# Slot attention: the three convolution operations of a step at three places of VectorE's program

**Trace summary.** How to read it: one execution, slowest core, us unless ns; L and a number is a source line. 1 busy time by engine, 2 the same in 40 slices (tenths; PEclk the granted TensorE clock), 3 DMA queues, 4 the chain that set the end, 5 groups by cost and what they waited for, 6 DMA issues and landing times. The chain is left out here.

```text
span 2124.5 us, 26989 instructions
## 1 busy us (share of the span) xinstructions
PE 1681.3 (79%) x8688; PEld 1275.1 (60%) x8688; DVE 1285.5 (61%) x3038; ACT 817.3 (38%) x1752; POOL 561.9 (26%) x725
## 2 busy tenths in 40 slices
PE   6358887877877878878788777779899968779998
PEld 2126666766666666666566667557566634765665
DVE  4366778767877877867877785234443322554442
ACT  3444454444444535535444443254221113222221
POOL 0154246336426515614623641021000000000000
PEclk9678998988988988988888898889899979889999
DMA  1600001000000000000000000361000010000000
GB/s 52 212 20 3 28 18 28 18 16 27 18 26 18 18 28 18 21 22 18 27 16 18 27 8 11 99 186 60 0 1 0 0 35 0 1 1 0 1 0 20
DMA packets 63902, 59.66 MB, mean 28 GB/s; under 512 B 12513, under 2 KB 58146, under 8 KB 62498
## 3 DMA queue, kind: packets, MB, share of 16 engines
q1 hardware_dynamic: 63778, 58.34, 9.1%
HBM read 40.50 MB, written 17.83 MB: 27 GB/s over the span
## 5 line engine op out<-in xcount | busy, mean ns | idle before, releaser
L492 PE MATMUL gsa_UR<-const,gsa_PT 128*128 128x128 f32 x736 | 150.7, 383 | 229.8 <-DVE gsa_PT L734 229.7
L641 DVE SCALAR_TENSOR_TENSOR gsa_raw<-gsa_pieceT,gsa_taps,gsa_raw 128x1022 f32<-128x1022 f32 (+2 forms) x192 | 278.1, 1448 | 18.6 <-ACT gsa_raw L537 14.0
L390 PE MATMUL gsa_V<-hT,gsa_weights 128*128 128x512 f32 x512 | 241.0, 615 | 49.5 <-DMA gsa_weights<-in_L_attn_a_Ww 27.4
L492 PEld LDWEIGHTS gsa_UR<-const,gsa_PT 128*128 128x128 f32 x736 | 127.8, 200 | 241.2 <-DVE gsa_PT L734 241.2
L1297 PE MATMUL ffn_ps_up<-w_up,ffn_hc 128*128 128x512 f32 x512 | 236.4, 606 | 0.0
L608 ACT ACTIVATE gsa_a<-gsa_UR,gsa_bias 128x128 f32<-128x128 f32 x128 | 45.9, 363 | 411.3 <-DVE gsa_bias L751 411.3
L390 PEld LDWEIGHTS gsa_V<-hT,gsa_weights 128*128 128x128 f32 x512 | 96.2, 198 | 151.8 <-issue 134.5
L819 POOL TENSOR_TENSOR gsa_F<-gsa_sum 128x512 f32<-128x512 f32 x32 | 36.7, 1146 | 475.5 <-DVE gsa_sum L697 475.5
L1297 PEld LDWEIGHTS ffn_ps_up<-w_up,ffn_hc 128*128 128x128 f32 x512 | 94.1, 194 | 100.2 <-issue 100.2
L1363 ACT ACTIVATE ffn_tg<-ffn_ps_up 128x512 f32<-128x512 f32 x64 | 38.2, 597 | 298.1 <-PE ffn_ps_up L1297 298.1
L1440 DVE SCALAR_TENSOR_TENSOR ffn_sg<-ffn_tg,ffn_ps_up 128x512 f32<-128x512 f32 x64 | 44.0, 687 | 143.0 <-ACT ffn_tg L1363 143.0
(11 more groups left out here) (266 smaller groups left out, 3956.4 us busy)
## 6 DMA issues: line engine op xcount, KB each, us to landing
n_scratch<-decay_n SPq DMA_DIRECT2D x16, 512.0 KB, 4.9
gsa_sum<-n_scratch SPq DMA_DIRECT2D x16, 512.0 KB, 3.8
o_scratch<-gsa_o SPq DMA_DIRECT2D x64, 128.0 KB, 2.0
gate_o<-o_scratch SPq DMA_DIRECT2D x8, 1024.0 KB, 5.4
gsa_weights<-in_L_attn_a_Wq SPq DMA_DIRECT2D x16, 128.0 KB, 2.4
gsa_weights<-in_L_attn_a_Wk SPq DMA_DIRECT2D x16, 128.0 KB, 2.4
gsa_weights<-in_L_attn_a_Wv SPq DMA_DIRECT2D x16, 128.0 KB, 2.5
gsa_weights<-in_L_attn_a_Ww SPq DMA_DIRECT2D x16, 128.0 KB, 2.4
```

Of the source, the lines that this page charges most:

```text
L390: last = nc.tensor.matmul(V[:, x], weights[:, hp, names.index(order[p]), k, :], hT[:, k, x * T:(x + 1) * T], start=k == 0, stop=k == KC - 1)
L492: last = nc.tensor.matmul(UR[:, 0, b, :], PT[:, x, b, :], ident, is_transpose=True, start=x == 0, stop=x == parts - 1)
L641: nc.vector.scalar_tensor_tensor(raw[:, p % 2, :, back:T], pieceT[:, p % 2, :, 0:T - back], taps[:, hp, j, KW - 1 - back:KW - back], raw[: ...
```

**Starting point.**

| | us | |
|---|---|---|
| median time of 3 runs | 2140.22 | |
| profiled execution, its own time | 2126.33 | |
| its span in the profile | 2124.5 | |
| TensorE busy | 1681.3 | 79% |
| VectorE busy | 1285.5 | 61% |
| ScalarE busy | 817.3 | 38% |
| GpSimd busy | 561.9 | 26% |
| in the stretch 150 to 1270 us (slot attention): VectorE busy | 863.34 of 1120.00 | |
| in the same stretch: TensorE busy, granted clock 0.88 | 873.21 of 1120.00 | |

**Reference program.**

```python
def short_conv(x, w):                       # KW = 4 taps
    K = w.shape[1]
    xp = jnp.pad(x, ((0, 0), (K - 1, 0), (0, 0)))
    t = x.shape[1]
    y = sum((xp[:, i:i + t] * w[:, i] for i in range(K)))
    return jax.nn.silu(y)

def step(carry, xs):                        # scanned over the positions
    Sk, Sv = carry
    q_t, k_t, v_t, w_t, g_t, b_t = xs
    gt = jnp.exp(g_t)
    bw = b_t[:, :, None] * w_t
    Sk = Sk * gt[:, :, None, :] + k_t[..., :, None] * bw[:, :, None, :]
    Sv = Sv * gt[..., None] + bw[..., None] * v_t[:, :, None, :]
    s = jnp.einsum('bhd,bhdm->bhm', q_t, Sk) * SCALE
    a = jax.nn.softmax(s, axis=-1)
    o_t = jnp.einsum('bhm,bhmd->bhd', a, Sv)
    return ((Sk, Sv), o_t)
...
q = short_conv(h @ Wq, cq)                  # likewise k, v and w
```

**Patch.**

`dve_conv` gets a parameter that says which of its three operations to issue. The first now stands ahead of the wait for the transposed rows (`pe_R`), the second behind the instruction that makes the exponential's bias, and the third where all three stood. No operation is added, and none changes its size.

```diff
-        def dve_conv(dve, h, hp, p):
+        def dve_conv(dve, h, hp, p, backs=range(1, KW)):
 
             q = NP * h + p
             j = min(names.index(order[p]), 2)
-            for back in range(1, KW):
+            for back in backs:
                 if back == 1:
                     dve.wait_ge(S["act_tap"], q + 1)
                 else:
...
                     last.then_inc(S["dve_KV"], 1)
+            if conv:
+                dve_conv(dve, *conv, (1,))
             dve.wait_ge(S["pe_R"], s + 1)
             nc.vector.tensor_reduce(negmax[:], UR[:, 0], X, ALU.max, negate=True).then_inc(S["dve_max"], 1)
             dve.wait_ge(S["dve_max"], s + 1)
             nc.vector.tensor_scalar(bias[:], negmax[:], SCALE, None, ALU.mult).then_inc(S["dve_bias"], 1)
+            if conv:
+                dve_conv(dve, *conv, (2,))
             if nxt:
                 dve_A(dve, nxt[3])
...
             if silu:
                 dve_silu(dve, *silu)
             if conv:
-                dve_conv(dve, *conv)
+                dve_conv(dve, *conv, (3,))
             if n < 2 and not last_head:
                 dve_sums(dve, h + 1, n)
```

**Effect.** New time over old: 0.9332, so faster.

The changed kernel takes 1990.7 us (median of 4 runs, 1990.15 to 1991.54) beside 2133.85 us before (median of 4 runs, 2124.39 to 2141.17): 143 us less, a ratio of 0.9332 (95% interval 0.9285 to 0.9378). The profiled execution spans 1988.8 us (2124.5 before).

What follows compares the result with a forecast made beforehand. VectorE was taken to bound slot attention, PT waiting for its tail. Gains of 2.6, 2.0, 3.3 and 1.4 us make 9.3 a head, 149 over sixteen heads, counted as 140: 2000 us, range 1960 to 2050.

Steps and rivals of the forecast that it cites:

- way to the other side: Slot attention: PT doesn't wait for the tail, nothing gained, overruns about 0.5 us a step over 64 steps: 2172 us; slower 0.02.
- The strongest rival: TensorE's transpositions: less idle time may hold its clock up and quicken the chain; counted as nothing, no chance given.
- Step 0: Tail of step 0 in slot attention: moved operations leave it, 2.6 us a head gained.
- step 1: Tail of step 1: 2.0 us a head gained, as GpSimd is at work there and may slow the moved operations.
- Step 3: Tail of step 3: 1.4 us a head gained, capped by TensorE's wait of 1.39 us ahead of step 0.
- Step 2: Tail of step 2: 4.0 of 6.03 us of operations leave it, 3.3 us a head gained.

**Why the prediction was right, and where its terms were off.**

The time forecast was 2000 us in a range of 1960 to 2050; 1990.7 was measured. Faster was right, and so was the main reason. That the sum came so close was luck in part, as its terms by step show below.

**The main cause is the shorter tail of VectorE's program.** The argument was that each step is as long as VectorE's chain, that PT, the product TensorE waits for, comes at the end of it, and that two convolution operations taken out of this tail and put into waits are gained nearly whole. After the change the kernel takes 1990.7 instead of 2133.85 us. Of 9.7 us saved a head (four steps, means over heads 1 to 13), 8.0 lie between a row maximum and the end of the next PT, so in VectorE's chain. TensorE's wait for PT fell from 229.8 to 124.3 us, and VectorE's waits for the row maximum, for the exponential and for the products that it copies into PM, 210 us in slot attention before, to 36. With either operation moved alone the kernel took 2080 and 2082 us. With the two moved operations left out altogether it took 0.9211 of the time before instead of 0.9332, so that some 148 us of VectorE's work cost only some 26 us in their new places.

The forecast's way to the other side was that PT does not wait for the tail, so that the moved operations only overrun their new waits: 2172 us. The overruns are real, the 26 us just named, but the tail was what PT waited for.

**The strongest rival,** that TensorE merely runs at a higher clock because it idles less, is the smaller part: with TensorE kept busy by repeated products and the convolution where it was, one row transposition fell from 383 to 299 ns, but the time only by 0.8% (0.5 to 1.1%), and PT came no earlier. It isn't nothing, though, and the forecast counted nothing for it: with the tail shortened, it has a hand in the terms of steps 0, 1 and 3. How much of the whole it makes there, no run separates.

By step, with 9.3 us a head forecast and 9.7 measured, the sum was right because errors cancelled:

- Step 0, 2.6 forecast, 3.8 measured; step 1, 2.0 and 2.4. PT of the next step came 3.2 and 1.4 us earlier after the row maximum, as the tail says; 2.55 us of operations left the tail of step 0, and the rest of the 3.2 is waits behind the row maximum that got shorter. Another 0.6 and 1.0 us came with faster transpositions: 12 of them took 2.45 and 2.81 us on the mean before and 1.53 after.
- Step 3, 1.4 forecast, 3.0 measured. The forecast took TensorE's wait of 1.39 us ahead of step 0 as a cap. TensorE does bind there now, since that wait is gone, but the cap was too low, because TensorE's own work ahead of it got faster: in the stretch of step 3 the granted clock rose from 0.89 to 0.98, toward the upper of its two levels (2.4 GHz), and the first products behind the transposition went from 1.92, 1.06 and 1.41 us to 1.27, 0.61 and 1.00. Nor did 1.39 us hold for every head: where the kernel's loop turns, from an odd head to the next, TensorE had waited 4.9 us, and step 3 to 0 fell there from 18.8 to 14.6 us.
- Step 2, 3.3 forecast, 0.5 measured: **this is the step that failed.** The forecast took 4.0 of the 6.03 us of the three operations as time that can leave the tail. But they were slow while GpSimd was at its products, and with less of them in the tail, what follows met GpSimd instead: three copies of 8 elements a partition went from 0.16 us each to 1.24, 1.21 and 2.29, each ending as a GpSimd product ended. Even with two operations left out step 2 took 19.33 us.

Behind step 2 stands GpSimd's chain for the next head, from the scan (a running sum) at the end of step 0, which it waits for, to its last product, which TensorE needs in step 3. Before, GpSimd ended 8.3 us ahead of that need (673.92 and 682.25 us in the timeline before):

```profile
670.56 3.36 POOL L860 TENSOR_TENSOR gsa_F<-gsa_F,gsa_wT 128x1024 f32<-128x1024 f32 x1
...
682.25 1.92 PE L423 MATMUL gsa_V<-const,gsa_F 128*128 128x128 f32 x8
```

In the changed kernel it ends 1.9 us ahead (619.25 and 621.14). Its chain also got longer, from 34.1 to 37.1 us, while VectorE was busy for 36.6 of the 37.1 us and for 27.3 of the 34.1 before; with the two moved operations left out it took 33.0. One group of its subtractions shows this, before and then after (the group's count | busy us, mean ns of one | idle before):

```profile
L830 POOL TENSOR_TENSOR gsa_F<-gsa_sum 128x128 f32<-128x128 f32 x112 | 41.3, 409 | 0.0
```
```profile
L834 POOL TENSOR_TENSOR gsa_F<-gsa_sum 128x128 f32<-128x128 f32 x112 | 96.4, 895 | 0.0
```

With the three copies moved to ScalarE, step 2 fell by 5.8 us, TensorE then waited 5.1 us a head for GpSimd, and the kernel took 1989.67 us, the same. So in the changed kernel the copies are where GpSimd's work holds VectorE up, and GpSimd's chain itself is the limit right behind them.

The Trainium skill, page "SBUF — State Buffer", section "Who interferes with whom", says that VectorE and GpSimd share one pair of ports, held by one of them for a whole instruction, and that VectorE contends for it with plain copies in a two-port mode and with two inputs from SBUF. The traces agree in kind: a copy of 0.16 us took up to 2.29, beside a GpSimd product of 2.35 that started 0.08 us earlier, and a convolution operation, which has two inputs from SBUF, took 1.28 us by itself and up to 3.40 beside a GpSimd product of 3.36 in the kernel before. Whether the copies ran in the two-port mode no trace here shows.

**What stays open:** the two moves together gave some 40 us more than the sum of each alone. The traces put most of this at step 2, where with a single move VectorE came to GpSimd's products earlier and its operations took longer beside them, and at step 0, where behind the loop's turn TensorE's granted clock was down to 0.62 in one of the slow heads with one move; no run separates these. And with the three copies moved to ScalarE in the kernel before, it took some 16 us less, twice what their own time explains; the other 8 us have no cause here.

**What to carry to other kernels.**

Work at the end of an in-order program that isn't needed there can be moved into waits higher up, and what it shortens is the tail: compare the wait's length with the operation's own; here some 26 of 148 us were lost to overruns. Before adding up the tail, ask for each stretch why its operations are slow: time that an operation loses beside another engine's work, here GpSimd's products, need not leave with the operation but can pass to the next instruction, however small. And when one engine gets out of the way, follow the slack of the others, here 8.3 us of GpSimd's that shrank to 1.9 and, once the copies were out of the way too, to a wait of TensorE's of 5.1.

**What the runs showed of the hardware that wasn't expected.**

- Copies of 8 elements a partition took 1.2 to 2.3 us instead of 0.16 on VectorE while GpSimd was at products of 1.3 to 2.4 us, and 0.20 to 0.21 us on ScalarE beside the same products. GpSimd's subtractions of 128x128 took 895 ns instead of 409 when VectorE's waits were filled.
- TensorE's 12 transpositions took 1.53 us after a wait of 1.4 to 1.6 us, 2.2 to 2.8 after 3.7 to 4.1 us (steps 1 and 2 before), and now one and now the other after 1.9 to 3.1 (one operation moved alone). Filling these waits with repeated products raised the granted clock over the span from 0.885 to 0.931 and brought some 17 us.
- Moves of the same kind did not add up: some 50 and 48 us less with one operation moved alone, 143 with both.
